# The values' product behind the third chunk of the shared expert instead of behind the second

## The edit

The values' product of group i moves from between chunks 1 and 2 of the shared expert to behind chunk 2 (of chunks 0 to 3) in the tensor engine's stream, and the scalar engine's copy of its result moves behind that chunk's GELU. Nothing else differs. The edit acts where a step has a shared expert's chunk: 13 of the 16 steps.

```diff
@@ scalar engine, step i
                 if ffn:
                     gelu(NK * s)
                     gelu(NK * s + 1)
-                evac_values(i)
                 if ffn:
                     gelu(NK * s + 2)
+                evac_values(i)
                 exponentials(i)
@@ tensor engine, step i
                     attend(a)
                 if ffn:
                     up(NK * s + 1)
+                    up(NK * s + 2)
                 values(i)
-                if ffn:
-                    up(NK * s + 2)
                 if a >= 0:
                     rank(a)
                 scores(i)
```

## The program it belongs to

```python
def xattn(k, v, q):                      # k = v = ctx (64, 77, 128), q = layernorm(x)
    kp, vp, qp = k @ Wk.T, v @ Wv.T + bv, q @ Wq.T + bq
    probs = softmax(qp @ kp.T / sqrt(128))
    return (probs @ vp) @ Wo.T + bo

def geglu(x, w1, w2, w3):                # 128 -> 512 -> 128
    return gelu(x @ w1) * (x @ w2) @ w3

x = x + xattn(ctx, ctx, layernorm(x))
xf = layernorm(x).reshape(-1, 128)
idx = argmax(xf @ Wg, axis=-1)           # 8 experts
x = x + geglu(xf, w1s, w2s, w3s) + where(idx == e, geglu(xf, W1[e], W2[e], W3[e]), 0) summed over e
```

## Baseline

| | before |
|---|---|
| median of 3 runs | 487.72 us (484.08 to 487.96) |
| profiled execution: own time, span | 485.06 us, 483.1 us |
| busy: tensor (PE), vector (DVE), scalar (ACT), GpSimd (POOL) | 443.3, 286.7, 263.0, 253.0 us |
| PE busy from 60 to 195 us (groups in full flow) | 132.42 of 135 us, granted clock 1.00 |
| PE busy from 225 to 470 us (routed stage) | 233.47 of 245 us, granted clock 0.96 |
| PE waits from 60 to 195 us that last over a matmul's end | 10, all ahead of the values' product, 2.6 us in all |

### One profiled run, no edit

One profiled execution on the slowest core, in us unless ns is written; L12 is line 12 of the kernel. 1 busy time (PEld: TensorE's weight loads), 2 busy tenths in 40 slices (PEclk: granted clock), 3 DMA queues, 4 the chain that ended last, 5 costly groups with the idle time before them and its releaser, 6 DMA issues.

```text
span 483.1 us, 10449 instructions
## 1 busy us (share of the span) xinstructions
PE 443.3 (92%) x3285; PEld 402.9 (83%) x3285; DVE 286.7 (59%) x798; ACT 263.0 (54%) x462; POOL 253.0 (52%) x392
## 2 busy tenths in 40 slices
PE   5577999999999999998776899999999999999985
PEld 5465888888888888887565899999999999999964
DVE  3565677766677666765534365656565656565533
ACT  2356655566655566654413276666666666666520
POOL 6854687767787767766472034444343434343430
PEclk9899999999999999997979599999999999999998
DMA  7221233312233212651157312222222322232013
GB/s 213 61 62 50 58 101 101 92 50 79 86 101 100 79 58 78 177 154 46 44 155 175 108 45 78 84 71 90 74 87 69 92 71 87 66 93 73 3 39 91
DMA packets 37032, 41.55 MB, mean 86 GB/s; under 512 B 4214, under 2 KB 30456, under 8 KB 36992
## 3 DMA queue, kind: packets, MB, share of 16 engines
q1 hardware_dynamic: 31136, 28.01, 20.6%
q0 software_dynamic: 5568, 12.63, 7.9%
q10 hardware_dynamic: 288, 0.42, 0.3%
HBM read 25.26 MB, written 16.69 MB: 87 GB/s over the span
## 4 chain that ended last, share of the span: by engine, by line
PE 79%; DVE 7%; issue 4%; DMA 4%; ACT 2%; SPq 2%; POOL 1%; POOLq 0%; DVEq 0%; ACTq 0%
PE bank L957 9%; PE bank L1060 8%; PE bank L1062 8%; PE bank L1061 8%; PE bank L1072 7%; PE xy L1072 7%; PE bank L946 4%; PE xy L892 4%; PE bank L948 4%; PE bank L947 4%; DVE res L590 3%; PE bank L901 3%; PE xy L921 3%; PE xy L881 2%; PE bank L909 1%
## 5 line engine op out<-in xcount | busy, mean ns | idle before, releaser
L438 POOL DMA_INDIRECT y<-row_buf,res x78 | 76.2, 978 | 133.9 <-DVE row_buf L811 128.4
L1060 PE MATMUL bank<-xh,w_t 128*128 128x256 f32 x312 | 95.6, 307 | 1.6 <-DVE xl L821 1.6
L410 POOL DMA_INDIRECT token_rows<-stage,pos x64 | 64.1, 1001 | 53.2 <-issue 52.9
L1062 PE MATMUL bank<-xh,w_t 128*128 128x256 f32 x312 | 89.0, 285 | 0.0
L1061 PE MATMUL bank<-xl,w_t 128*128 128x256 f32 x312 | 88.9, 285 | 0.0
L538 ACT CAST w_t<-w 128x1024 fp32r x78 | 81.3, 1044 | 13.1 <-issue 11.8
L804 DVE TENSOR_TENSOR sg<-sge,bank 128x512 f32<-128x512 f32 x78 | 53.4, 685 | 52.1 <-ACT sge L546 52.1
L546 ACT ACTIVATE sge<-bank 128x512 f32<-128x512 f32 x78 | 46.6, 597 | 64.6 <-PE bank L1062 61.4
L946 PE MATMUL bank<-parts_s,w 128*128 128x512 f32 x128 | 57.3, 447 | 10.9 <-DVE sg L680 7.4
L482 ACT ACTIVATE sge<-bank 128x512 f32<-128x512 f32 x64 | 38.5, 601 | 45.3 <-PE bank L948 44.0
L957 PE MATMUL bank<-w,sg 128*128 128x128 f32 x480 | 62.3, 287 | 0.8 <-DVE sg L680 0.8
(11 more groups left out here) (148 smaller groups left out, 772.7 us busy)
## 6 DMA issues: line engine op xcount, KB each, us to landing
res<-token_rows SPq DMA_DIRECT2D x39, 257.0 KB, 2.8
res<-x SPq DMA_DIRECT2D x16, 256.0 KB, 3.5
raw<-L_ffn_W SPq DMA_DIRECT2D x16, 256.0 KB, 3.7
cxT<-ctx_t SPq DMA_DIRECT2D x16, 154.0 KB, 2.8
token_rows<-padding SPq DMA_DIRECT2D x9, 257.0 KB, 5.2
y<-row_buf,res POOLq DMA_INDIRECT x78
token_rows<-stage,pos POOLq DMA_INDIRECT x64, 2.9
res<-y SPq DMA_DIRECT2D x1, 768.0 KB, 4.7
```

Of the source, the lines that this page charges most:

```text
L410: nc.gpsimd.indirect_dma_start(rows, bass.IndirectOffsetOnAxis(ap=pos[g % 4][:, j:j + 1], axis=0), stage[g % STAGES][:, j * ROW:(j + 1) * ...
L438: nc.gpsimd.indirect_dma_start(out_rows, bass.IndirectOffsetOnAxis(ap=row_in[t.slot][:, j, 2 * D:ROW].bitcast(I32), axis=0), row_out[t.slo ...
L1060: mm(dst, hi, xh[q][:, :], start=True, stop=False)
L1062: last = mm(dst, lo, xh[q][:, :], start=False, stop=True)
```

## A guess before measuring

The tensor engine was taken as the limit in the pipelined groups. Gaps of 1.3 us instead of 0.42, about 0.85 us more in thirteen groups, make 11 us, taken as 10: 497.5 us, range 492 to 502.

## Timing with the edit

The edit cost 2.4% of the run time.

| | before | after |
|---|---|---|
| median | 487.21 us (484.08 to 487.96, 4 runs) | 498.49 us (497.09 to 499.40, 4 runs) |
| ratio | | 1.0242, 95% interval 1.0187 to 1.0296 |
| span of the profiled execution | 483.1 us | 495.8 us |
| PE busy from 60 to 195 us | 132.42 us | 127.19 us |
| one group in full flow (start of `attend` to the next) | 14.62 us | 15.50 us |

What follows compares the result with a forecast made beforehand.

Steps and rivals of the forecast that it cites:

- The tensor engine is the limit in the groups: Pipelined groups, 60 to 195 us: tensor engine busy 132.4 of 135 us at clock 1.00, so its waits are paid in full.
- The wait of the values' product for the reading of the attention result: Tensor engine between chunks 1 and 2: next matmul possible at 135.41, values start at 135.83; the 0.42 us per group goes.
- The gate half of chunk 2 loses 0.2 us to the GELU of chunk 1: Chunk 2 right behind chunk 1: its gate half waits for the GELU ending at 135.52, starts near 135.6, 0.2 us late.
- The up half loses 1.1 us to the product of chunk 1: Chunk 2's up half waits for the vector engine's product, ending at 137.34; it starts near 137.4, 1.1 us late.
- About 0.85 us more in each group: Sum per group on the tensor engine: gaps of 1.3 us instead of 0.42, about 0.85 us more; thirteen groups make 11 us.
- The first groups, still filling, may lose less: First of the thirteen groups, while the pipeline fills: smaller loss possible, so 10 us was taken instead of 11.
- Everything behind (scores, exponentials, transposes) moves along: Work behind the new gaps in each group: shifts later with them, by about 0.85 us per group.
- The strongest way to the other side: Chunk 1's vector product early enough: only the removed wait counts, 13 x 0.42 = 5 us, 482.5 us; faster by over 1%: 0.03.

## Looking back

### Why the prediction was right, and where its sum was off

The main cause of the measured outcome (487.21 to 498.49 us, ratio 1.0242): with the values gone from between chunks 1 and 2 of the shared expert, the up half of chunk 2 stands still for about 1.02 us in each of 13 groups (steps of the pipeline), until the vector engine has multiplied chunk 1 out of the one bank that both chunks use. With the values left behind chunk 2 and only that product moved ahead of the statistics in the vector engine's order, the kernel took 490.97 us beside 489.69 us for the kernel before (ratio 1.0022).

The prediction was 497.5 us, slower by about 2%.

- *The tensor engine is the limit in the groups, so its waits are paid in full.* Held: a group grew from 14.62 to 15.50 us, by what its waits and the restarts behind them grew, and no later slack gave any back.
- *The wait of the values' product for the reading of the attention result, 0.42 us a group, goes away.* Held: the values start 0.24 us after the matmul ahead of them.
- *The gate half of chunk 2 loses 0.2 us to the GELU of chunk 1.* Measured 0.17.
- *The up half loses 1.1 us to the product of chunk 1, which stands behind the residual, the logits and the statistics.* Measured 1.02, with that very order in the vector engine's timeline: the product could have started at about 144.07 us of that trace and started at 145.06. The Trainium skill, "PSUM — Partial Sum Buffer", section "Engine vs sequencer instructions", says that the vector engine's queue is strictly first in, first out, and that matmuls run in program order. The trace agrees on both: the product waited behind work that it does not need, and the values, free to start once the attention result had been read (from about 144.1), stood behind the waiting up half.
- *About 0.85 us more in each group.* Measured 0.84 to 0.89, but in part by luck, as its parts were off by small amounts in opposite directions: the waits grew by 1.19 - 0.42 = 0.77 us, not by the forecast's 1.3 - 0.42 = 0.88, and the rest is a restart that was not in the sum. The first matmul of each waiting half is followed by the next after 0.33 to 0.34 us instead of 0.23, so the halves pay 0.1 us each, less the 0.09 us that chunk 2 used to pay behind the values (0.77 + 0.21 - 0.09 is 0.89).
- *The first groups, still filling, may lose less, so 10 us instead of 11.* This step failed. The first of the thirteen lost 0.84 us and the last 0.87 (in the first the new wait was longer, 1.24 us, and so was the removed one, 0.66); together they lost 11.36 us in the trace, and the medians differ by 11.28. Without the discount the forecast would have been 498.5.
- *Everything behind (scores, exponentials, transposes) moves along.* Held: from the scores to the next chunk the tensor engine took 0.90 us, before 0.89, so nothing was caught up there. With the scalar engine's later copy alone the kernel took 489.93 us beside 490.32 (ratio 0.9975), so that copy is no part of the loss.
- *The strongest way to the other side: a product that came early enough would leave only the gain of 5 us.* No run reached it. With the product right behind the residual the wait was gone, but the one-hot choice came later, the ranks waited for it, and the kernel took 496.89 us beside 490.32 (1.0153). With the product behind the logits 0.27 us of the wait stayed, and the kernel only drew level (1.0022). With the scores' product moved into the gap, the values still behind chunk 2, the kernel took 488.12 us beside 490.32 (0.9985): level with the kernel before.

### What to carry to other kernels

In this kernel the work between two uses of one bank was no filler that could be moved at will: it hid the time in which another engine empties the bank. Before moving it, take from the trace when that engine's instruction starts and ends in its own order, and compare with the time at which the next use would be ready; the difference is the price per pass (here 1.02 us a group, against the 0.42 us of the old wait that the move saved). A wait can be cured on the engine that releases, too, but what is pulled ahead there pushes something else back: here the product right behind the residual took 0.98 us of waiting away and made 0.67 us of another one.

### What was not expected of the hardware

A wait costs the tensor engine more than the gap. In all waiting halves of chunk 2 (in 13 groups) the matmul behind the first one came 0.33 to 0.34 us after it, against 0.23 us in an unbroken chunk (in one group of the kernel after 143.97 to 144.31 and 145.79 to 146.12, against 144.31 to 144.54). Nearly the same spacing follows a change of the kind of matmul without a wait (0.31 to 0.32 us behind the values in the kernel before). In the rows the weights of the first matmul behind a wait are loaded only at the wait's end (both start at 145.79), in an unbroken chunk one matmul ahead (143.12 for the matmul of 143.35); that the restart is this load is a reading of the rows, and no run tested it. It is 0.1 us a time; two such restarts instead of one, in thirteen groups, are (0.21 - 0.09) x 13, some 1.6 us of the 11.

A gap of a microsecond in every group of 15.5 us did not lower the granted clock: it stayed at 1.00 from 60 to 195 us, the 2.4 GHz level.

The Trainium skill, "Perfetto Trace Analysis", section "Optimization Strategy", says that a gap repeating on the engine that should be saturated can mean too little SBUF or PSUM for the next tile. The trace agrees as far as the single bank goes, since the up half waits for the bank's reader; a second bank was not tried. The runs show that the reader's place in its own engine's order set 0.75 of the 1.02 us.
